# Deformable attention: one tap in nine of three images sampled by dense hat weights instead of gathers

**Profile.** The page is one execution under the profiler, slowest core; times in us unless marked ns, Lnnn a source line. Parts: engine busy times, 40 slices in busy tenths (PEclk is TensorE's granted clock), DMA queues, the critical chain, the costliest instruction groups (busy, mean ns, idle before and its releaser), DMA issues.

```text
span 1726.8 us, 11448 instructions
## 1 busy us (share of the span) xinstructions
PE 771.9 (45%) x3084; PEld 324.2 (19%) x3100; DVE 907.1 (53%) x1238; ACT 356.0 (21%) x588; POOL 1112.6 (64%) x1167
## 2 busy tenths in 40 slices
PE   2964001720174056447554545602415458007877
PEld 1523000310033022002221111201201113003213
DVE  5313354335363357655757764744448654724636
ACT  2312001200031023223022332101203232003451
POOL 2077777777777777777777777777777777750000
PEclk9986555865577556678566676655556668556797
DMA  3122121222212121111212111121111111210000
GB/s 134 48 61 82 52 82 53 69 65 67 68 51 83 52 81 54 52 54 53 59 50 54 53 53 54 51 59 54 50 52 53 52 53 52 59 38 0 0 0 6
DMA packets 47782, 93.31 MB, mean 54 GB/s; under 512 B 22784, under 2 KB 23808, under 8 KB 47488
## 3 DMA queue, kind: packets, MB, share of 16 engines
q0 software_dynamic: 36864, 75.57, 15.9%
q1 hardware_dynamic: 10880, 17.31, 2.9%
HBM read 81.28 MB, written 11.53 MB: 54 GB/s over the span
## 4 chain that ended last, share of the span: by engine, by line
POOL 64%; issue 22%; PE 8%; DVE 5%; ACT 1%; DMA 0%; POOLq 0%; DVEq 0%; ACTq 0%
POOL arena L315 63%; PE PA L666 1%; PE PB L687 1%; PE PC L716 1%; PE PA L558 1%; DVE pmax L994 1%; PE PA L584 0%; DVE arena L1057 0%; DVE arena L1014 0%; PE PC L558 0%; PE PA L520 0%; PE PD L696 0%; DVE arena L1053 0%; DMA neighbourhoods<-arena 0%; DVE arena L1004 0%
## 5 line engine op out<-in xcount | busy, mean ns | idle before, releaser
L315 POOL DMA_INDIRECT arena<-neighbourhoods,arena x1152 | 1100.9, 956 | 428.0 <-issue 428.0
L918 DVE TENSOR_TENSOR arena<-arena,desk 128x2304 f32<-128x2304 f32 x32 | 81.7, 2554 | 450.9 <-DMA arena<-neighbourhoods,arena 450.3
L666 PE MATMUL PA<-arena 96*128 96x512 bf16 x256 | 111.5, 457 | 224.8 <-DVE pmax L994 198.2
L994 DVE TENSOR_REDUCE pmax<-PA 128x1 f32<-128x512 f32 x256 | 167.2, 688 | 84.0 <-PE PA L666 83.9
L454 ACT ACTIVATE arena<-PC 128x512 f32<-128x512 f32 x256 | 146.2, 596 | 204.7 <-PE PC L716 203.3
L397 ACT ACTIVATE arena<-arena 128x36 f32<-128x36 f32 x32 | 7.4, 233 | 738.2 <-DVE arena L928 738.2
L520 PE MATMUL PA<-const,arena 128*64 128x128 f32 (+1 forms) x128 | 24.0, 351 | 260.7 <-DVEq L1091 200.0
L716 PE MATMUL PC<-arena 99*128 99x512 bf16 x256 | 111.8, 460 | 61.9 <-ACT arena L454 55.2
L941 DVE TENSOR_REDUCE arena<-arena 128x64 f32<-128x2304 f32 x32 | 127.9, 3998 | 1.1
L570 PE MATMUL PE<-const,arena 128*128 128x128 f32 x80 | 18.3, 372 | 207.8 <-ACT arena L350 207.8
L666 PEld LDWEIGHTS PA<-arena 96*128 96x128 bf16 x256 | 25.1, 102 | 339.2 <-issue 335.0
(11 more groups left out here) (212 smaller groups left out, 1121.8 us busy)
## 6 DMA issues: line engine op xcount, KB each, us to landing
arena<-neighbourhoods,arena POOLq DMA_INDIRECT x1152
neighbourhoods<-arena SPq DMA_DIRECT2D x8, 1280.0 KB, 5.3
arena<-taps_in SPq DMA_DIRECT2D x1, 2768.0 KB, 11.7
const<-consts_in SPq DMA_DIRECT2D x1, 1084.0 KB, 9.4
y_out<-arena SPq DMA_DIRECT2D x4, 256.0 KB, 2.7
arena<-select_in SPq DMA_DIRECT2D x1, 768.0 KB, 13.1
xt<-x_in SPq DMA_DIRECT2D x1, 0.2 KB, 7.6
```

The lines of the kernel that those rows point to most:

```text
L315: pool.indirect_dma_start(out=nbr[:, h, j, :], out_offset=None, in_=tables[b], in_offset=bass.IndirectOffsetOnAxis(ap=slot[:, h, j:j + 1], ...
L666: pe.matmul(s_bank[i % 2], qs[0:KS, q:q + P], ks[0:KS, k:k + 512], start=True, stop=True)\
L918: ch.link(V.tensor_tensor(prod.rearrange("p (g j c) -> p g j c", g=G, c=HC), keys, qdesk.unsqueeze(2).to_broadcast([P, G, 4 * K2, HC]), AL ...
L994: V.tensor_reduce(pmax[:, i:i + 1], s_bank[i % 2], AX.X, ALU.max).then_inc(s["max_ready"], 1)
```

**Starting point.**

- time, median of 3: 1724.51 us (1722.61 to 1726.44)
- the profiled execution: 1728.57 us, span 1726.8 us
- busy: GpSimd, VectorE, TensorE, ScalarE: 1112.6, 907.1, 771.9, 356.0 us
- chain that ended last: GpSimd, issue, TensorE, VectorE: 64%, 22%, 8%, 5%
- gathers (line 315): 1,152, mean 956 ns, the first starts at 89.6 us, the last at 1540.3 us
- VectorE's end of tile 7, of tile 15 (start of line 902): 469.06 us, 843.28 us
- VectorE's waits for gathers between these two: 7.36 + 27.30 + 29.19 + 4.19 + 4.55 + 10.80 us in six tiles, none in two
- VectorE's end of tile 23, of tile 31: 1150.80 us, 1557.95 us
- granted TensorE clock, 143 to 520 us, 520 to 940 us, 1640 to 1727 us: 0.61, 0.65, 0.86

**Reference program.**

```python
# B, H, W, C = 4, 32, 32, 64; G, HC, K2 = 4 groups, 16 channels, 9 taps; x: (4, 32, 32, 64) f32
py = h_pos + base_y + off_y ; px = w_pos + base_x + off_x      # per group, tap and token
out = gather(y0, x0) * (1 - wy) * (1 - wx) + gather(y0, x0 + 1) * (1 - wy) * wx \
    + gather(y0 + 1, x0) * wy * (1 - wx) + gather(y0 + 1, x0 + 1) * wy * wx   # outside the image: 0
k, v = out_of_k * mask, out_of_v * mask                       # 9 taps x 4 groups for each token
attn = softmax(q . k over the 9 taps); conv_out = attn . v
x = x + proj(conv_out)                                        # then per image, on 1024 tokens:
t = t + self_attention(layer_norm(t))                         # 4 heads of 16
t = t + top2_of_8_experts(layer_norm(t))
```

**Patch.** In images 1 to 3 the last tap (number 8) of each of the 4 groups is no longer gathered: GpSimd issues 32 gathers for a tile. Instead the sampled keys and values of that tap are computed for all 1,024 tokens of the image as a product of the image (1,024 places) with weights relu(1-|y-py|) * relu(1-|x-px|). TensorE spreads the positions over the partitions, ScalarE makes the two hats, TensorE picks the y hat for 8 blocks of 128 places (`share`), VectorE multiplies by the x hat (8 products of 1,024 elements a tap and group), TensorE sums (`mix`) and folds. The result goes by HBM (`whole_entries`) into the slot as corner 0 with weight 1; the other corners have weight 0. The first stage's four steps now stand before tiles 0 and 1 (or 4 and 5) of a turn, two before each, and the four dense taps of the image before tiles 2 and 3 (6 and 7), two before each. Some loops over images are unrolled.

```diff
+WHOLE = tuple(g * K2 + K2 - 1 for g in range(G))
+NW = len(WHOLE)
+FETCHED = tuple(j for j in range(GK) if j not in WHOLE)
...
-                        for j in range(GK):
+                        for j in (FETCHED if b else range(GK)):
                             pool.indirect_dma_start(
...
+            def hats(n):
+                if n % NW == 0:
+                    act.wait_ge(s["table_written"], (n // NW + 1) * 32 + 32)
+                if n >= 2:
+                    act.wait_ge(s["weight_ready"], 8 * (n - 1))
+                for axis, hat in ((1, x_hat[n % 2]), (0, y_hat[n % 2])):
+                    for hf in range(2):
+                        i = 4 * n + 2 * (1 - axis) + hf
+                        act.wait_ge(s["spread_ready"], i + 1)
+                        act.activation(hat[:, 512 * hf:512 * hf + 512], (PD, PE)[hf][:, :], ACT.Abs, scale=-1.0, bias=column)\
+                            .then_inc(s["spread_read"], 1)
+                    act.wait_ge(s["spread_read"], i + 1)
+                    act.activation(hat, hat, ACT.Relu, scale=-1.0, bias=1.0).then_inc(s["hat_ready"], 1)
...
+            def load_entries(t):
+                act.wait_ge(s["slot_ready"], t + 1)
+                if t % T == 0:
+                    for written in entries_written:
+                        act.wait_ge(written, 16 * (NW // 2) * (t // T))
+                act.dma_start(nbr[:, t % 2, K2 - 1::K2, 0:2 * HC], whole_entries[t]).then_inc(entry_loaded[t % 2], 16)
...
-                    if first is not None and t < 4:
-                        first_steps[t](first)
-                    if second is not None and t >= 4:
-                        first_steps[t - 4](second)
+                    image = first if t < 4 else second
+                    if image is not None:
+                        for i in (0, 1):
+                            if t % 4 < 2:
+                                first_steps[2 * (t % 4) + i](image)
+                            else:
+                                whole((image - 1) * NW + 2 * (t % 4 - 2) + i)
...
+                def spread(n):
+                    for axis in (1, 0):
+                        for hf in range(2):
...
+                            for t in range(4):
+                                place = places[:, 4 * hf + t, n % NW, axis:axis + 1]
+                                last = pe.matmul((PD, PE)[hf][:, t * P:t * P + P], place.to_broadcast([P, P]), ident,
+                                                 start=True, stop=True)
+                            last.then_inc(s["spread_ready"], 1)
...
+                def share(n, i):
+                    hf, q = i // 2, i % 2
+                    for pair, bank in enumerate((PA, PC)):
+                        if 8 * n + 2 * i + pair >= 2:
+                            pe.wait_ge(s["weight_ready"], 8 * n + 2 * i + pair - 1)
+                        for r in (2 * pair, 2 * pair + 1):
+                            rows = slice(32 * r, 32 * r + 32)
+                            last = pe.matmul(bank[:, 512 * (r % 2):512 * (r % 2) + 512],
+                                             pick[rows, P * q:P * q + P],
+                                             y_hat[n % 2][rows, 512 * hf:512 * hf + 512], start=True, stop=True)
+                        last.then_inc(s["shares_ready"], 1)
...
+                def mix(n, i):
...
+                    for r in range(4):
+                        last = pe.matmul(PB[32 * r:32 * r + 32, :], kv_tokens[:, 2 * r + q, 32 * g:32 * g + 32],
+                                         weights[i % 2][:, r, :], start=(q == 0), stop=(q == 1))
+                    last.then_inc(s["mixed"], 1)
...
+                for n in range(first, first + NW):
+                    pe.wait_ge(s["hat_ready"], 2 * n + 2)
+                    share(n, 0)
+                    if n < first + NW - 1:
+                        spread(n + 1)
+                    for i in range(1, 4):
+                        share(n, i)
+                        mix(n, i - 1)
+                    mix(n, 3)
+                    pe.wait_ge(s["partial_kept"], 2 * n + 2)
...
-            with pe.Fori(0, 3) as b:
+            first_stage(0)
+            for b in (1, 2):
                 first_stage(b)
+                whole_taps(b)
             pe.wait_ge(s["sel_ready"], 2)
...
             first_stage(3)
+            whole_taps(3)
...
+            def whole(n):
+                dve.wait_ge(s["hat_ready"], 2 * n + 2)
+                for i in range(4):
+                    hf = i // 2
+                    if 4 * n + i >= 2:
+                        dve.wait_ge(s["mixed"], 4 * n + i - 1)
+                    across = x_hat[n % 2][:, 512 * hf:512 * hf + 512].unsqueeze(1).to_broadcast([P, 2, 512])
+                    for pair, bank in enumerate((PA, PC)):
+                        dve.wait_ge(s["shares_ready"], 8 * n + 2 * i + pair + 1)
+                        V.tensor_tensor(weights[i % 2][:, 2 * pair:2 * pair + 2, :],
+                                        bank[:, :].rearrange("p (c n) -> p c n", c=2), across, ALU.mult)\
+                            .then_inc(s["weight_ready"], 1)
```

More of the change, by code:

```diff
@@ L112, in build @@
                   for b in range(B)]
+        whole_entries = nc.dram_tensor("whole_entries", (B * T, P, NW, 2 * HC), F32, kind="Internal").ap()
         const = sb("const", [P, NCONST])
@@ L192, in build @@
         xc, yout = (m.take(P, T * C).rearrange("p (t c) -> p t c", t=T) for _ in range(2))
-        r8 = [m.take(P, T * E).rearrange("p (t e) -> p t e", t=T) for _ in range(7)]
+        r8_all = m.take(P, 7 * T * E)
+        r8 = [r8_all[:, T * E * i:T * E * i + T * E].rearrange("p (t e) -> p t e", t=T) for i in range(7)]
         m = Carve(probs)
@@ L217, in build @@
         sq = m.take(P, T * C).rearrange("p (t c) -> p t c", t=T)
+        m = Carve(probs)
+        weights = [m.take(P, 4 * 512).rearrange("p (c n) -> p c n", c=4) for _ in range(2)]
+        kv_tokens = osum.rearrange("p (i c) -> p i c", i=T)
+        wide_stage = stage.rearrange("p c n -> p (c n)")
+        x_hat = [wide_stage[:, N * i:N * i + N] for i in range(2)]
+        entries = [wide_stage[:, 2 * N + 256 * i:2 * N + 256 * i + 256].rearrange("p (t c) -> p t c", t=T)
+                   for i in range(2)]
+        y_hat = [qs[:, 2 * N * i:2 * N * i + 2 * N].bitcast(F32) for i in range(2)]
+        places = r8[0].rearrange("p t e -> p (t e)").rearrange("p (t w a) -> p t w a", t=T, a=2)
+        pick = r8_all[:, T * E:T * E + 256]
+        column = cst("base")[:, 2 * (K2 // 2) + 1:2 * (K2 // 2) + 2]
         PA, PC = (ps(n, [P, 1024]) for n in ("PA", "PC"))
@@ L253, in build @@
         var2_ready std2_ready t2_ready t2_transposed t2T_ready logits_ready lshift_ready lexp_ready expert_ready
-        expert_used y_ready stored steps3b steps3c steps3d steps3n""".split()
+        expert_used y_ready stored pick_ready kv_turned kv_tokens_kept places_ready spread_ready spread_read hat_ready
+        shares_ready weight_ready mixed partial_kept entries_ready entries_kept entries_written0
+        entries_written1 entry_loaded0
+        entry_loaded1 cleared steps3b steps3c steps3d steps3n""".split()
         s = {n: sem(n) for n in names}
         gathered = [s["gathered0"], s["gathered1"]]
+        entries_written = [s["entries_written0"], s["entries_written1"]]
+        entry_loaded = [s["entry_loaded0"], s["entry_loaded1"]]
         x_tok = x.rearrange("b h w c -> (b h w) c").rearrange("(t p) c -> p t c", p=P)
         out_tok = out.rearrange("b h w c -> b (h w) c").rearrange("b (t p) c -> b p t c", p=P)
+        by_entry = whole_entries.rearrange("(b t) p w n -> b w p t n", b=B)
         tab_img = [t.rearrange("(c p g) n -> p c (g n)", c=CHUNKS, p=P) for t in tables]
@@ L379, in keep_images @@
                                    ACT.Identity, bias=cst("bdw_kv")).then_inc(s["kvpad_ready"], 1)
+                if b:
+                    act.wait_ge(s["kv_turned"], b)
+                    act.activation(kv_tokens, PC[:, :].rearrange("p (i c) -> p i c", i=T), ACT.Copy)\
+                        .then_inc(s["kv_tokens_kept"], 1)
+                if b > 1:
+                    for written in entries_written:
+                        act.wait_ge(written, 16 * (NW // 2) * (b - 1))
                 table_half(b, 0)
@@ L392, in mask_exp @@
                         .then_inc(s["em_ready"], 1)
+            def hats(n):
[12 more added lines that the diff above has]
+            def whole(n):
+                if n % NW == 0:
+                    hats(n)
+                if n % NW < NW - 1:
+                    hats(n + 1)
+                for hf in range(2):
+                    act.wait_ge(s["mixed"], 4 * n + 2 * hf + 2)
+                    act.activation(ov[:, hf, :], PB[:, :], ACT.Copy).then_inc(s["partial_kept"], 1)
+                act.wait_ge(s["entries_ready"], n + 1)
+                if n >= 2:
+                    act.wait_ge(entries_written[n % 2], 16 * (n // 2))
```

(93 more changed lines are left out.)

**After the run.** Run time went down by 3.8%.

| | before | after |
|---|---|---|
| time, median | 1724.87 us (1722.61 to 1726.44, 4 runs) | 1660.03 us (1655.93 to 1661.71, 4 runs) |
| the profiled execution | 1728.57 us, span 1726.8 us | 1661.34 us, span 1659.5 us |
| gathers | 1,152, first and last start 89.6 and 1540.3 us | 1,056, first and last start 87.4 and 1473.7 us |
| from VectorE's last attend on (line 918, now 1092) to the end | 1542.9 to 1726.8: 184 us | 1476.3 to 1659.5: 183 us |

The ratio is 0.9617 (95% interval 0.9603 to 0.9632): 65 us faster. The time came from between the first and the last gather, since what follows the last one is as long as before.

The account below looks back on a forecast made before the run. GpSimd's gathers were taken to bound the kernel: 1724.5 us less 121 for 96 gathers left out, plus 75 of stalls in turn 1, gives 1678 us, 8 in 10 between 1635 and 1740.

Parts of the forecast that it names:

- What bounds the kernel: Between first and last gather GpSimd sets the time, 1.26 us a gather, while VectorE keeps up through two slots.
- The price of a dense tap: VectorE's 9.2 us of multiplications plus 8 to 20 us on TensorE, partly in step, taken as 18 us a tap.
- The price of an fp32 product: On TensorE, four fp32 products of 512 columns take 0.5 us at full clock and 0.95 at half.
- the 8 to 20 us put down for TensorE: Estimate for a dense tap's spread, shares, mix and fold, partly in step with VectorE.
- Row groups: On TensorE, products in two row groups at a time were put at the same price.
- the rival: Shares run one after another at half clock, 30 us a tap, ending at 1792 us; slower by over 0.2% had 0.17.
- Turn 0 absorbs its taps: VectorE waits 27 to 29 us a tile for gathers; 36 us of taps overrun by 7 to 9, absorbed by slots.
- Turn 1's chain on VectorE: VectorE's work in turn 1: 290 us, plus 72 for four taps and about 35 for packed first steps, 397 us.
- The stalls: In turn 1 VectorE's 397 us exceed 322 us of gathers, so 75 us come back as stalls of GpSimd.
- Turns 2 and 3 gain in full: There VectorE has 286 us of work against 322 us of gathers, so nothing of the gain is lost.
- The way to 1792 us: At 30 us a tap, turn 0 stalls by 60 us and turn 1 by 128; slower by over 0.2% had 0.17.

**Why the prediction was right, and which term was mis-sized.**

The kernel became 65 us faster, and the cause is the 96 gathers that GpSimd no longer makes, worth 1.26 us each (121 us): with these gathers left out, the old order of the first steps and nothing in the gathers' place (the last tap then not computed) it took 1604.5 us against 1725.9. Of that, VectorE gave back 57.8 us around turn 1 (the eight tiles in which image 3's first stage and image 0's attention run), by releasing the gather slots late.

- What bounds the kernel. Predicted: GpSimd's gathers, with VectorE's attend tied to them through two slots. Shown: with the dense work done and all 36 gathers kept, the kernel took 1746.1 us, and the stalls fell from 59.3 us to 16.9.
- The price of a dense tap. Predicted 18 us; measured 17.6 for those of image 1 before tile 2, and 65.5 us for the four in turn 1 (577.3 to 612.5 and 627.4 to 657.7) against 72. The multiply of 1,024 elements took 1.22 us where 1.15 was scaled from one of 2,304 elements and 2.55 us (which gives 1.13): the cost per instruction had been scaled away. The Trainium skill (VectorE: DVE Perf Modes, "The TRN2 errata — SBUF-src ops pay a fixed extra latency per instruction") gives (N+151)/0.96 ns for an fp32 tensor_tensor add; for N = 1,024 that is 1,224 ns, and the trace agrees with 1,224 for a multiply, though one operand here is in PSUM.
- The price of an fp32 product. Predicted: four of 512 columns in 0.5 us at full clock and in 0.95 at half. That was a misreading: a product leaves two records (the kernel before makes 256 of this kind, its trace has 512), so the eight records in 1.07 us (granted clock 1.00) and in 1.90 us (0.53) are four products, at twice the price assumed. The tap came out at its price all the same, since the 8 to 20 us put down for TensorE were wide enough: it was busy 31.7 of the 35.2 us of the two taps before tile 2. That part is luck.
- Row groups. Predicted: two shares in different row groups at the price of one. Shown: a pair ran in 1.13 us, and in the same kernel two pairs together, in four row groups, from 233.74 to 234.87, also 1.1 us, at a granted clock of 1.00; four shares at 0.50 took 2.1 us. One after another, as the rival had it, was not the case. The Trainium skill (TensorEngine Tiling (Array Packing), Key Properties) says that different tiles can load weights and run matmuls in parallel; the trace agrees.
- Turn 0 absorbs its taps. It did for GpSimd: no stall before 531 us. The room was smaller than said: VectorE's waits before the four tiles that got taps were 29.4, 22.0, 29.5 and 22.0 us, not 27 to 29. And VectorE left the turn late: it ended tile 7 at 478.0 us, against 469.1 in the kernel before, and turn 1 carried that on.
- Turn 1's chain on VectorE. Predicted 397 us (290 for what was there, 72 for the taps, 35 for the first steps packed two to a tile); measured 391.8. The runs give the parts: without taps in turn 1 it was 319 us less the waits for gathers, and with image 3's first steps one to a tile besides 293. So the taps added 72.5 us (7 more than their own stretches) and packing 26.
- The stalls. Predicted 75 us, measured 57.8: this is the term that was mis-sized. 75 came as chain less gathers, 397 - 322, as if VectorE had no head start on entering turn 1. It had one: it released the slot for tile 9 at 478.0 us, when GpSimd was free for that tile at 490.9, so 12.8 us ahead, and left with nothing in hand. 391.8 - 322 - 12.8 = 57.0, against 57.3 us of stalls before tiles 10, 13, 14 and 17. So of the 18 us between 1678 and 1660, 13 are the head start and 5 the shorter chain.
- Turns 2 and 3 gain in full. They did but for 0.5 us at tile 18; the 3.1 us at tile 17 are the last of turn 1's chain. VectorE's work in them, without the waits for gathers, had been 273 and 290 us in the kernel before, where 286 was said for both; either is under 322.
- The way to 1792 us. With 30 us a tap turn 1 would have stalled by 290 + 120 + 35 - 322 = 123 us, and not by 128. Its condition, shares one after another, did not come true.
- What the 57.8 us consist of. With dense taps in images 1 and 2 only, the kernel took 1667.3 us and stalled once, 21 us; with image 3's first steps one to a tile besides, it took 1647.7 and didn't stall. With the first steps packed and no dense work at all it stalled 13.5 us. So about 37 go with image 3's taps, 13 with packing alone, and 7.5 with the taps of turn 0 once there is packing. The prediction had the first two in its sum but could not tell them apart, and the first theory after the result, that the taps of turn 1 were nearly all of it, fell with the 1667.3.

One part stays argued: that these shares add up in any order. The runs took away the taps of turn 1 first, then the packing; packing was not taken away while turn 1's taps stayed.

**What to carry to other kernels.**

When work is moved off the engine that bounds, add up the chain of the engine it goes to, stage by stage, waits included, against the new and shorter period: the gain is the period's, less the chain's excess in each stage, plus the head start with which the stage is entered. Work moved into a stage where that excess is below zero is worth its full time: 64 gathers replaced from the quiet turn, with image 3's first steps left one to a tile, gave 77 us (1647.7) of the 81 they are worth. Work moved into the full stage still pays for what it takes there: the 32 gathers of image 3 are worth 40 us and gained 7 (1660.0 against 1667.3, first steps packed in both). All 96 replaced with image 3's first steps spread out was not run. And price a stall by the chain, not by its length: when ScalarE made one exponential ahead of its copies, one stall became 18 us shorter and the kernel only 6 us faster.

**What the runs showed that was not expected.**

- TensorE is busy 995 us instead of 772, and its mean granted clock rose from 0.67 to 0.74. From 143 to 520 us it was 0.61 before and 0.75 with the dense taps between; without dense work but with the other changes it was 0.59 and 0.60 there. What the clock itself gave to the time was not measured.
- The engines' order within one step cost more than the work: an exponential of 0.23 us held VectorE for 16.2 us, as it stood behind the filter convolution's copies on ScalarE. Putting it first gave back 6 us at most, as 8.4 us of waits for matmuls took its place.
- The dense work's own traffic (12 stores of 128 KB landing in 2.3 us, 24 loads of 64 KB in 2.4 us) left GpSimd's time for a gather as it was: 944 ns in the median before and after.
